# Layer 0's beginning: separate load counts, a split load of the tables, and the chunk buffer's zeros in a turn of their own

**Profile.** How to read it: one execution, slowest core, us unless ns; L and a number is a source line. 1 busy time by engine, 2 the same in 40 slices (tenths; PEclk the granted TensorE clock), 3 DMA queues, 4 the chain that set the end, 5 groups by cost and what they waited for, 6 DMA issues and landing times.

```text
span 1297.7 us, 26750 instructions
## 1 busy us (share of the span) xinstructions
PE 1109.6 (86%) x10208; PEld 824.0 (64%) x10224; DVE 975.6 (75%) x2240; ACT 654.3 (50%) x1244; POOL 508.0 (39%) x498
## 2 busy tenths in 40 slices
PE   3897998999999998628778998898999999988965
PEld 2676676877777777415556766576666675666653
DVE  2587787778778777557687977877878897879763
ACT  2562655566565664214445564655556546545422
POOL 3131323324233331354444744544364435445221
PEclk9898999999999998868899998999999999989998
DMA  5000000000000000170000000000000000000000
GB/s 162 7 10 6 10 2 21 2 14 4 13 6 9 6 9 6 33 279 4 8 11 9 12 11 11 11 12 3 9 11 12 1 11 11 9 19 20 9 21 17
DMA packets 24844, 27.32 MB, mean 21 GB/s; under 512 B 8416, under 2 KB 20080, under 8 KB 24208
## 3 DMA queue, kind: packets, MB, share of 16 engines
q1 hardware_dynamic: 24288, 24.84, 6.8%
q10 hardware_dynamic: 432, 0.79, 0.2%
HBM read 16.11 MB, written 2.10 MB: 14 GB/s over the span
## 4 chain that ended last, share of the span: by engine, by line
PE 28%; DVE 18%; ACT 4%; DMA 3%; issue 3%; SPq 1%; POOL 1%; POOLq 0%; DVEq 0%; ACTq 0%
PE bank L1257 4%; PE bank L1229 3%; PE bank L1221 2%; DMA l_s<-l_x 2%; DVE l_sq L1702 2%; PE bank L1267 2%; PE bank L1373 2%; PE bank L1381 1%; DVE sim_max L1728 1%; DVE l_sq L1708 1%; DVE sim L1734 1%; DVE norm L1698 1%; PE bank L1319 1%; DVE l_qk L1710 1%; DVE e_n L1094 1%
## 5 line engine op out<-in xcount | busy, mean ns | idle before, releaser
L774 POOL TENSOR_TENSOR y<-y,part 128x256 f32<-128x256 f32 x128 | 95.6, 747 | 253.8 <-ACT part L692 252.8
L1563 POOL TENSOR_TENSOR l_turned<-l_qk,l_rot 128x256 f32<-128x256 f32 x128 | 108.4, 878 | 98.2 <-ACT l_qk L1440 98.2
L692 ACT ACTIVATE part<-bank,mix 128x128 f32<-128x128 f32 x272 | 85.1, 367 | 89.8 <-PE bank L560 87.0
L1567 POOL TENSOR_TENSOR rnorm<-norm,half_pow 128x16 f32<-128x16 f32 x32 | 106.9, 3339 | 3.2 <-DVE norm L1699 2.2
L1257 PE MATMUL bank<-l_w,l_h 128*128 128x512 f32 x192 | 95.9, 623 | 12.5 <-DMA l_w<-L_ffn_w 7.8
L1546 POOL TENSOR_TENSOR e_rstd<-e_var,half_pow 128x4 f32<-128x4 f32 x32 | 36.3, 1133 | 164.9 <-DVE e_var L1090 164.8
L560 PE MATMUL bank<-w_down_t,hid 128*128 128x128 f32 x544 | 90.7, 291 | 9.7 <-DVE hid L953 8.3
L560 PEld LDWEIGHTS bank<-w_down_t,hid 128*128 128x128 f32 x544 | 77.1, 195 | 29.0 <-issue 16.4
L683 ACT ACTIVATE tanh_g<-bank 128x256 f32<-128x256 f32 x136 | 52.8, 388 | 77.8 <-PE bank L552 67.2
L551 PE MATMUL bank<-xn_t,w_in_t 128*128 128x256 f32 x272 | 86.6, 401 | 0.6 <-issue 0.6
L552 PE MATMUL bank<-xn_t,w_in_t 128*128 128x256 f32 x272 | 82.5, 385 | 0.0
(11 more groups left out here) (266 smaller groups left out, 2994.4 us busy)
## 6 DMA issues: line engine op xcount, KB each, us to landing
l_v<-l_v SPq DMA_DIRECT2D x32, 130.0 KB, 2.3
l_w<-L_ffn_w SPq DMA_DIRECT2D x2, 1557.0 KB, 12.4
e_w<-L_attn_w SPq DMA_DIRECT2D x2, 1536.0 KB, 8.7
w_in_t<-L_ffn_w_in SPq DMA_DIRECT2D x4, 512.0 KB, 5.6
kv_chunks<-kv SPq DMA_DIRECT2D x128, 16.0 KB
w_down_t<-L_ffn_w_down SPq DMA_DIRECT2D x4, 256.0 KB, 5.9
x<-attn SPq DMA_DIRECT2D x32, 32.0 KB
x_loc<-x SPq DMA_DIRECT2D x4, 256.0 KB, 6.2
```

Source lines behind the costliest of these rows:

```text
L692: last = act.activation(part[:, n % 2, t, :], M.tile(job)[:, t * D:(t + 1) * D], ACT.Copy, scale=mix[:, p, t, e:e + 1])
L774: ins = pool.tensor_tensor(y[:, p], y[:, p], part[:, n % 2], ALU.add)
L1563: last = pool.tensor_tensor(turned[:, t, hs, to], qk[:, t, hs, src], by, ALU.mult)
L1567: pool.tensor_tensor(rnorm[:, t, :], norm2[:, t, :], half_pow[:], ALU.pow).then_inc(SL["rnorm"], 1)
```

**Starting point.**

- median of 3 runs: 1294.76 us (1294.68 to 1295.83)
- the profiled execution's own time: 1299.84 us
- its span: 1297.7 us
- TensorE busy (matmuls): 1109.6 us, 86%
- VectorE / ScalarE / GpSimd busy: 75% / 50% / 39%
- mean granted TensorE clock: 0.95 of full speed
- bytes moved by DMA: 27.32 MB

**Reference program.**

```python
xn = _layernorm(x, axis=-1)                       # x: (8, 256, 128) float32
# attention of layer 0
q, k, v = xn @ Wq, xn @ Wk, xn @ Wv               # 8 heads of 16
f = xn @ Wf1 @ Wf2; log_f = log_sigmoid(f); s = 1 - exp(log_f)
ov = _gsa(q, k, v, s, log_f)                      # two scans over the 256 tokens, softmax over 64 slots
out = rms(ov * sigmoid(xn @ Wg1 @ Wg2)) * norm_w @ Wo
# experts of layer 0
scores = sigmoid(xn @ gate_w.T); top 8 of scores + expert_bias
y = sum_e combine_e * (silu(xn @ w_gate_e) * (xn @ w_up_e)) @ w_down_e + shared expert
x = x + out * silu(y)
```

**Change tried.** The single count for the small loads becomes four: the identity (the first 128 columns of the tables) is loaded by a transfer of its own, issued before any wait; `first_loads` counts the gate and forget weights and Wq, Wk, Wv, issued once GpSimd has cleared `w_fg`; the rest of the tables and the other small weights stay in `loads`. TensorE waits for the three counts at the piece that needs them. VectorE waits for no load ahead of the norm, and the scaling of `w_out` becomes the first piece of its read-out stream. The memset of `kv_chunks` leaves the initial memsets and becomes GpSimd's first turn (stream c), with a semaphore that SyncE awaits before it writes chunks. The turn strings of all five engines are other ones, for all of layer 0.

```diff
-        pairs = [(tables[:], const[0]),
-                 (w_q[:], w["Wq"]), (w_k[:], w["Wk"]), (w_kv[:, 0:D], w["Wk"]), (w_kv[:, D:2 * D], w["Wv"]),
-                 (w_f2[0:GDK], w["Wf2"]), (w_f2[64:64 + GDK], w["Wf2"]), (w_f2[32:32 + GDK, 0:D], w["Wg2"]),
+        first_pairs = [(w_q[:], w["Wq"]), (w_k[:], w["Wk"]), (w_kv[:, 0:D], w["Wk"]), (w_kv[:, D:2 * D], w["Wv"])]
+        pairs = [(tables[:, P:], const[0][:, P:]), (w_f2[0:GDK], w["Wf2"]), (w_f2[64:64 + GDK], w["Wf2"]), (w_f2[32:32 + GDK, 0:D], w["Wg2"]),
                  (w_out[:], w["Wo"]), (norm_w[:], w["norm_w"].rearrange("(p a) -> p a", a=1)),
                  (gate_t[:], w["gate_w"]), (route_bias[:], w["expert_bias"].partition_broadcast(P))]
...
             def _(sync):
-                sync.wait_ge(init, 1)
-                for dst, src in fg_pairs:
-                    sync.dma_start(dst, src).then_inc(wide_loads, 16)
+                sync.dma_start(ident, const[0][:, 0:P]).then_inc(ident_load, 16)
+                sync.wait_ge(fg_clear, 1)
+                for dst, src in fg_pairs + first_pairs:
+                    sync.dma_start(dst, src).then_inc(first_loads, 16)
                 for dst, src in pairs:
                     sync.dma_start(dst, src).then_inc(loads, 16)
                 for dst, src in expert_pairs:
                     sync.dma_start(dst, src).then_inc(expert_loads, 16)
                 def slot_attention():
+                    sync.wait_ge(chunks_clear, 1)
...
             def _(pe):
                 def slot_attention():
-                    pe.wait_ge(loads, N_LOADS)
-                    pe.wait_ge(wide_loads, N_FG)
+                    pe.wait_ge(ident_load, 16)
...
+                        if b == 0:
+                            pe.wait_ge(first_loads, N_FIRST)
                         job = (b, "fg1")
...
+                        if b == 0:
+                            pe.wait_ge(loads, N_LOADS)
                         G.wait_emptied(pe, (b, "fg1"))
...
                 pool.memset(w_fg[:], 0.0)
+                pool.drain().then_inc(fg_clear, 1)
...
-                pool.memset(kv_chunks[:], 0.0)
                 pool.drain().then_inc(init, 1)
                 pool.wait_ge(init, 1)
+                def clear():
+                    pool.memset(kv_chunks[:], 0.0)
+                    pool.drain().then_inc(chunks_clear, 1)
+                    yield
...
             def _(dve):
-                dve.wait_ge(loads, N_LOADS)
-                dve.tensor_scalar(w_out[:], w_out[:], norm_w[:], None, ALU.mult).then_inc(scaled, 1)
...
                 def slot_attention():
                     step = Chain(dve, SG["step"])
+                    dve.wait_ge(loads, N_LOADS)
...
                 def read_out():
                     step = Chain(dve, SR["step"])
+                    dve.wait_ge(loads, N_LOADS)
+                    dve.tensor_scalar(w_out[:], w_out[:], norm_w[:], None, ALU.mult).then_inc(scaled, 1)
+                    yield
...
                 def moe():
                     step = Chain(dve, SM["step"])
                     dve.wait_ge(init, 1)
+                    dve.wait_ge(loads, N_LOADS)
...
 TURNS0 = {
     "tensor": (
-        "ggggmmggmmmmgggmmggmgmmggmmmgmgmmmmggmmggmmggggggggmmmmgggrgggrmggrmmmrgggmmggmgrmrgmgmmggggggggggggggmmmmgggr"
+        "ggggmmggmmmgggmmggmmgmmgmgmmgmgmmmmggmmggmmggggggggmmmmgmggrmgggrggrmmmrgggmggrgrmmgmgmggggggggggggggmmmmgmgg"
...
     "gpsimd": (
-        "nnggmmmmmmmmmmmmgmgnmrmmmmmgmgmrmmmmmmmmmmmmmmggnmmrmmmmmmmmmmmmmmmggmmmmmmmmmmmrmmmmmmggmmmmmmmmmmmrmmmmmmggmm"
+        "cnnggmmmmmmmmmmmmmgmgnmrmmmmgmgmrmmmmmmmmmmmmmggmmrnmmmmmmmmmmmmmmggmmmmrmmmmmmmmmmmmggmmmmrmmmmmmmmmmmmmgmg"
...
     "vector": (
-        "nnnggmmmmmmmgggggmmggmmggmmggmggmggmmggggmgnrrmggrrnrrrrrmgggmggrmggrggrggmggmggmmmmggggmgmrrggrrrrrrrmgggmggmm"
+        "nnrnggmmmmmmgggmggmmggmggmmggmggmggmmgggmggmnrrggmrrnrrrrrmgggrggmggrggrggmggmggmmmmgggmggmmrrggrrrrrrrmgggmgg"
```

More of the change, by code:

```diff
@@ L257, in layer0 @@
         part = sb("part", P, 2, NT, D)
-        loads, expert_loads, wide_loads = sem("loads"), sem("expert_loads"), sem("wide_loads")
+        loads, expert_loads, first_loads, ident_load = sem("loads"), sem("expert_loads"), sem("first_loads"), sem("ident_load")
         x_loads = [sem(f"x_loads{p}") for p in range(NP)]
-        init, scaled = sem("l0_init"), sem("out_scaled")
-        pairs = [(tables[:], const[0]),
-                 (w_q[:], w["Wq"]), (w_k[:], w["Wk"]), (w_kv[:, 0:D], w["Wk"]), (w_kv[:, D:2 * D], w["Wv"]),
-                 (w_f2[0:GDK], w["Wf2"]), (w_f2[64:64 + GDK], w["Wf2"]), (w_f2[32:32 + GDK, 0:D], w["Wg2"]),
+        fg_clear, init, chunks_clear, scaled = sem("fg_clear"), sem("l0_init"), sem("chunks_clear"), sem("out_scaled")
+        first_pairs = [(w_q[:], w["Wq"]), (w_k[:], w["Wk"]), (w_kv[:, 0:D], w["Wk"]), (w_kv[:, D:2 * D], w["Wv"])]
+        pairs = [(tables[:, P:], const[0][:, P:]), (w_f2[0:GDK], w["Wf2"]), (w_f2[64:64 + GDK], w["Wf2"]), (w_f2[32:32 + GDK, 0:D], w["Wg2"]),
                  (w_out[:], w["Wo"]), (norm_w[:], w["norm_w"].rearrange("(p a) -> p a", a=1)),
@@ L269, in layer0 @@
                         for dst, src in ((w_in_t, w["w_in"]), (w_down_t, w["w_down"]))]
-        N_LOADS, N_FG, N_EXPERTS = 16 * len(pairs), 16 * len(fg_pairs), 16 * len(expert_pairs)
+        N_LOADS, N_FIRST, N_EXPERTS = 16 * len(pairs), 16 * len(fg_pairs + first_pairs), 16 * len(expert_pairs)
         g_jobs = (["x_t", "fg1", "qk", "kv", "f0", "f1", "gate", "mid0", "mid1", "decay", "near0", "near1"]
@@ L776, in moe @@
                             yield
-                turns(TURNS0["gpsimd"], n=norm(), g=slot_attention(), r=read_out(), m=moe())
+                turns(TURNS0["gpsimd"], c=clear(), n=norm(), g=slot_attention(), r=read_out(), m=moe())
             @block.vector
             def _(dve):
-                dve.wait_ge(loads, N_LOADS)
-                dve.tensor_scalar(w_out[:], w_out[:], norm_w[:], None, ALU.mult).then_inc(scaled, 1)
                 def norm():
@@ L1804 @@
     "sync": (
-        "ggrgrggrgrgrgrrr"),
+        "ggrgrgrgrgrgrgrr"),
     "tensor": (
-        "ggggmmggmmmmgggmmggmgmmggmmmgmgmmmmggmmggmmggggggggmmmmgggrgggrmggrmmmrgggmmggmgrmrgmgmmggggggggggggggmmmmgggr"
-        "gggmrggrmmmrgggmmggmmgmmgmgmmgmgmmmmgrgmmmmgrgmmmgggmgggggmmmmgmgggggrggrrgggmmgmrgmgmmgmgmmmggmmgmgmmmggmmggm"
-        "mggmmgmmmgmmmggrmmgmggrmmgggmggrmrmmgggrmgmmgmmgmgmgmmmgrgmmmmggmmggmmggggmmgmmmgmmmggrmmgmggrmmgggmggrmrmmggg"
-        "rmgmmgmmgmgmgmmmgrgmmmmggmmggmmggggmmgmmmgmmmggrmmgmggmmgggrmggrmmmrggmmgrmmgmrmmgmmmgmmgmgmmmggmmggmmmmggmmmm"
@@ L1811 @@
-        "ggmmgggmmgmmggmrgrgggggmmmmgmmmgmrmmmrgmgmmgrmmmgrmmmgmmmmgmmmmgmmgmrmmmgmgrggggmmggggmmgmmmgmmmggmmmmgmmgmmrm"
-        "mmrmmrmmmrmmmmmmrr"),
-    "scalar": (
[L1814 to L1818, removed]
+        "ggggmmggmmmgggmmggmmgmmgmgmmgmgmmmmggmmggmmggggggggmmmmgmggmrgggmrggrmmmrgggmggrgrmmgmgmggggggggggggggmmmmgmgg"
@@ new lines @@
+        "mrgggmrgrgmmmrgggmmggmmgmmgmgmmgmgmmmmgrgmmmmgrgmmmggggmggggmmmgggrgggrggrmmmrgggmmmgmmgmmmgmmmgmgmmgmgmmmmgrg"
+        "mmmmgrgmmmgggmgggggmmmmgmgggggrggrrmmgggmmrmmgmmmmgmmgmmgmgmmgmgmmmmgrgmmmmgrgmmmgggmgggggmmmmgmgggggrggrrmmgg"
+        "gmmrmmgmmmmgmmgmmgmgmmgmgmmmmgrgmmmmgrgmmmgggmgggmmggmmgmggggrggrmmrmmgmmmrgmggmmmgmmmgrmmgmmmmgmmmmgmmmmgrgmm"
+        "mggmmmgmgggggggmmgmmgmmmmgmmggmrmggmmgrmgmmmrmgmrmmggmmmgmrmmgmmmgmmgmgmgrggmmgmgmmmggmmmmggggmmgmmmmgmmmmggmm"
+        "gmmgmmrmmmrmmrmrrr"),
@@ new lines @@
+    "scalar": (
+        "ggggmmggggmmgggmmmmmmmmmmmmmmmmmmmgggggmmggggmmggmmgggmggggmmgggmmrmmmmggggmgmmggggmmggmmgggmggggmmgggmmmmmmmm"
+        "mmmmmmmrmmmmmmmggggmmgmmggggggggggmgggmmgmgmgmmmmmmmmmmmmmmmmmmrmmmmmmmgggmggmmggggggmmgmggggggmmgmmgmgmmmmmmm"
+        "mmmmmmmmmmmrmmmmmmmgggmggmmggggggmmgmggggggmmgmmgmgmmmmmmmmmmmmmmmmmmrmmmmmmmgggmggmmggmgmgggmggggmgmmmmggmmmg"
+        "mgmmmgmmmrmmmmmmmmmmmmmmmmmmmmmggggmmgmmmgggmmmmgmmggmmggmmgmgmmgmmggmmmgmmmgmmmgmmmrmmmmmmmmmmmmmmmggggmmmmmg"
+        "mmmmgmgmmggmmgmmmmmmmmmr"),
@@ L1819 @@
     "gpsimd": (
-        "nnggmmmmmmmmmmmmgmgnmrmmmmmgmgmrmmmmmmmmmmmmmggnmmrmmmmmmmmmmmmmmmggmmmmmmmmmmmrmmmmmmggmmmmmmmmmmmrmmmmmmggmm"
-        "mmmmmmrmmmmmmmmmgmgmmmmmmmmmmmrmmmmmmmmmmmmmmmmmmmmrmm"),
+        "cnnggmmmmmmmmmmmmmgmgnmrmmmmmgmgmrmmmmmmmmmmmmggmmrnmmmmmmmmmmmmmmmggmmmmrmmmmmmmmmmmmmggmmmmrmmmmmmmmmmmmmgmg"
+        "mmmrmmmmmmmmmmmmmmmmmmmgmgmmmrmmmmmmmmmmmmmmmmmmmmmmmmr"),
     "vector": (
-        "nnnggmmmmmmmgggggmggmmggmmggmggmggmmggggmgnrrmggrrnrrrrrmgggmggrmggrggrggmggmggmmmmggggmgmrrggrrrrrrrmgggmggmm"
@@ L1828 @@
+        "mmggrmggmmggmmggmmggmgrggrgmgmrrmggrrmmrmrrnrmrngmgmgmggmggrmmggmmggmmggmmggmmgggggrmrggrrmmrrmmrrrmrmgmrmggmg"
+        "mgmggrmggmmggmmggmmggmmgggggnrmrggrrmmrrmmrrrmrmgmrmggmgmgmggrmggmmggmmggmmggmmggggrmrmgmgrrmmrrmgmrmrrrrmmgmg"
+        "grmgmgmggmmmmggmmggmggrmggmrmmmgmgmmgmgmmgrrmgmgrrrmrrmrrmmrmgmmggmggggmrmgmgmmgmgmgrmgmggmmmgmmgmgmgmgmmrrmrr"
+        "rmrrrrrrr"),
 }
```

**Predicted.** TensorE's in-order program, busy 475 of 560 us in layer 0, was taken to carry the router's earlier start through: 1294.8 − 6.1 = 1288.7 us, with nothing for the new order; range 1281.5 to 1294.5 us.

**Outcome.** Run time stayed within half a per cent, down by 0.4%.

| | before | changed |
|---|---|---|
| median | 1295.11 us (22 runs, 1293.80 to 1300.68) | 1291.30 us (22 runs, 1286.48 to 1295.92) |
| ratio to before | | 0.996, 95% interval 0.9947 to 0.9972 |
| profiled execution, its own time | 1299.84 us | 1289.53 us |
| its span | 1297.7 us | 1287.2 us |

The ratio is 5.2 us faster, 3.6 to 6.9 us by its interval; the two medians differ by 3.8 us. Most times of the kernel before lie near 1295 us and some near 1300 us, and its profile is of the second kind. So places and orders are read from the traces here, and how much a change is worth from the timed runs.

A forecast was written before the change was run, and what follows sets the result against it.

The forecast's parts named there:

- The norm starts at 4.8 us, the first transpose near 9 us: Kernel start: norm needs only the tokens, starting near 4.8 instead of 14.2 us; first transpose from 18.18 to about 9 us.
- The router waits for the last expert weights and starts at 19.2 us: TensorE after four turns: experts complete near 19.1 us, router at about 19.2 us, 6.1 us earlier, with 3.2 us new waiting.
- The advance passes through whole: Layer 0, TensorE busy 475 of 560 us: the router's 6.1 us earlier start should pass through to the layer's end.
- The new order is worth nothing: All eight batches of layer 0: new turn order not priced, nothing at the centre, some 4 us either way.
- Layer 1 is untouched: Layer 1: unchanged but for its starting time.
- The strongest rival: Layer 0: reordered turns make TensorE wait about 1 us more per batch, 8 us in all, ending at 1296.7 us.

**Why the time came out near the forecast, by two misses that offset each other.**

Forecast were 1288.7 us, 6.1 us won by the start and nothing by the new turn order. Measured was a ratio of 0.996, 5.2 us faster (3.6 to 6.9), with a median of 1291.30 us. The gain has two sources of about equal size: the start alone, with the old turn order, made the kernel 2.7 us faster (the last loads are issued 3.9 us and the router starts 6.0 us earlier in the changed kernel), and the new turn order alone, with the old start, 3.9 us. That the sum came near the forecast is luck: the start gave less than 6.1 us and the order more than nothing. In the traces 2.2 us of the start's advance go because TensorE, having stood 4.02 us for all expert weights, runs at a granted clock of 0.52 for the next 9.7 us; with that wait removed the kernel was 13.3 us faster than before.

- **The norm starts at 4.8 us, the first transpose near 9 us.** Right: 4.38 and 8.27 us against 14.24 and 18.18 before. VectorE no longer waits for any weight ahead of the norm, and TensorE's first wait is for the identity alone (the two counts of the small loads became three).
- **The router waits for the last expert weights and starts at 19.2 us.** Right: 19.31 us, with 4.02 us of standing (3.2 forecast). With the loads issued 4.1 to 4.3 us later and the norm left early, the router went to 24.50 us and the kernel fell back to 0.998 of the time before (0.9963 to 0.9997). The new order alone, with the old start, was at 0.997, so the early norm without early loads won nothing that the times show: the experts' landing, not the norm, sets the gain. With a count for each four experts, so that the router waits for none of them, it started at 15.25 us and the kernel was at 0.9897 (0.9876 to 0.9918), 13.3 us faster than before.
- **The advance passes through whole.** This step failed, at its beginning only. With the new order in both kernels, old against new start, the router is 6.1 us earlier, VectorE's product to_mid, an early step of the first batch's attention, 3.9 us, and then the end of every batch 3.8 to 3.9 us. The 2.2 us between went into the matmuls behind the wait: the granted clock was 0.52 from 19.3 to 29 us where the old start had 1.00, and a pair of expert matmuls took 1.06 instead of 0.59 us. With eight unread matmuls in the wait the clock stayed at 1.00 to 29 us and to_mid came 2.3 us earlier, at 31.40 us; so the idle stretch brought it. The forecast counted the wait as lost time only and not as the cause of slower work behind it. These 3.9 us are from one pair of traced executions; the timed runs give the start 2.7 us with the old order and, as the difference of two ratios, 1.3 us with the new one, so its worth in the usual execution is known only as some 1 to 4 us.
- **The new order is worth nothing.** This failed too. With the order alone the kernel was at 0.997 (0.9955 to 0.9984), 3.9 us faster than before; with the start alone at 0.9979 (0.9964 to 0.9994), 2.7 us. The two make 6.6 us, both together measured 5.2; the intervals are about 2 us wide to each side, so the split is known no better than that. In the traces, the new order with the new start ends layer 0 3.45 us earlier than the old order; with the old start the seven batches after the first took 429.37 instead of 433.18 us at the same mean clock of 0.97. Which of the moved turns does it wasn't tried.
- **Layer 1 is untouched.** Right to 1 us: from the end of layer 0 to the end it took 754.9 us before and 755.9 us after.
- **The strongest rival, 1 us lost per batch by the reordered turns.** Excluded: the order alone made the kernel faster.

The Trainium skill, page "TensorE: Matmul & The Clock Gate", section "What's actually happening", says that the clock depends on how busy TensorE has been, with 1.2 GHz when idle, and that activity brings the full clock back. The traces agree where the clock falls behind the wait: 3.9 us without a matmul ahead of the 0.52, and 1.00 once the same stretch was filled. They agree less on the return: the clock stayed at 0.52 through 9.7 us in which TensorE was busy 9.41 us, and at 0.50 through 13.5 us with 11.80 us of work after the longer wait. Here the measurement decides: the wait of 4.02 us cost 2.2 us more than itself.

With the grouped counts 2.8 of the microseconds won come behind batch 0, and in the traces they go with the clock: batches 1 and 2 took 4.9 us less than in the changed kernel at clocks of 0.96 and 1.00 instead of 0.92 and 0.95, batches 3 and 4 took 2.1 us more at 0.97 instead of 1.00. Open is what sets where the clock falls there, or in a stretch such as 33 to 46.5 us of the kernel before (0.62), how often an execution has such a stretch, and why the new order is the faster one.

**What to carry to other kernels.**

When one count covers many loads, every reader waits for the slowest of them: taking the norm and the first transpose out from behind that count moved the transpose by 9.9 us, and leaving the experts in one count gave most of that back. Splitting the experts' count as well brought 13.3 us instead of 5.2. Before pricing an earlier start, find the next wait in the same engine's program, and count the low clock behind it along with the wait. Where a change comes with a new instruction order, time the order alone; here it was worth about as much as the start. And before reading a few microseconds off two traces, compare their granted clocks stretch by stretch.

**What the runs showed of the hardware.**

TensorE's granted clock stayed at 0.50 to 0.52 for 9.7 to 13.5 us of nearly unbroken matmuls after 4 to 9 us without work; keeping it busy with unread matmuls avoided that stretch, but in the traced execution another of 13 us at 0.51 followed from 29 us, behind a sparser one. With grouped counts a stretch as sparse (6.04 of 9.70 us busy) was followed by 1.00.

At the start of a trace the durations contradict the clock column. It says 1.00 from the first transposes at 8.27 us on, but they took 421 and 448 ns there and 273 ns each in batch 1 at 71.0 us, and the projection with w_k at 12.80 us took 1.06 us, like a pair of expert matmuls of its shape at 0.52 (0.59 us at 1.00). So the first matmuls ran at the lower rate, in the kernel before too (421 and 448 ns at 18.2 us), and the difference between the kernels holds none of it. The transposes of batches 0 and 1 in the changed kernel:

```profile
L339 PE MATMUL bank<-tables,xn x2: 421/434/448, 8.3 to 8.5; 128*128 128x128 f32 x2
```
```profile
L339 PE MATMUL bank<-tables,xn x2: 273/273/273, 71.0 to 71.1; 128*128 128x128 f32 x2
```

The smallest early transfers got slower in company: the 8 KB loads of w_fg landed 1.6 and 1.8 us after their issue when SyncE started at 5.18 us, and 3.4 and 3.9 us after it when they ran beside the tokens. With these loads issued from 5.30 us again, both landed after 1.7 us. TensorE's first matmul with w_fg stood for ScalarE's xn_t each time, not for them.
